# Finish stage: whole rounding operations of two tiles alternate on DVE, each tile's last three a step later; PE makes all gates of a tile first; scales in two buffers

## The chip, the cores and the metric

One Trainium2 chip, one of its cores. The metric is the device time of one launch in microseconds (us); lower is better. The engines are PE (TensorE, matrix products), DVE (VectorE), ACT (ScalarE), POOL (GpSimd) and SP (SyncE, which here only issues DMAs). Each runs its own instructions in program order and waits on semaphores for the others.

## The reference, cut to what matters

The kernel computes two blocks on 8 x 1024 tokens of width 128. The change is in the last of them, in the feed-forward branch with rounding to FP4:

```python
def fp4_quant_dequant(x):                 # blocks of 16 along the last dim
    scale = jnp.max(jnp.abs(xb), axis=-1, keepdims=True) / 6.0
    scale = jnp.maximum(scale, jnp.float32(1e-12))
    xn = xb / scale
    idx = jnp.searchsorted(_MID, jnp.abs(xn))
    q = _GRID[idx] * jnp.sign(xn) * scale
...
gate = fp4_linear(x, w_gate)              # 128 -> 352
y = fp4_linear(x, w_up)                   # 128 -> 352
h = jax.nn.silu(gate) * y
return fp4_linear(h, w_down)              # rounds h, then 352 -> 128
...
o = o * jax.lax.rsqrt(jnp.mean(o * o, axis=-1, keepdims=True) + EPS) * rms_w
o = o.reshape(B, L, P) @ Wo
...
x = x + _L1_attn_ref(...) + _L1_ffn_ref(...)
```

## The kernel before

The kernel is a row of passes, each a block of instructions for every engine with a barrier behind it. Two matter here: `delta_pass`, the recurrence of the attention branch over 32 chunks, and `finish_pass`, which makes the feed-forward branch, normalises the attention's output `o` and adds all up. `finish_pass` goes over 16 tiles of 512 tokens, each of four sub-tiles of 128.

What one tile `t` needs in `finish_pass`, by the names of the code:

- SP `load`: brings `x_in` (256 KB, the rounded input) and `o_in` (256 KB); `store` writes `result` out.
- PE `up_proj`: for each of four sub-tiles one product for the gate (bank `fin_g`) and one for the up-projection (bank `fin_u`). `turn_h`: twelve transposes of the rounded hidden values `hid_f` into `fin_h`. `project`: 20 products into `fin_f` (`acc`, the attention output, three pieces of `hT`).
- ACT `silu`: copies gate and up out of the banks, sub-tile by sub-tile. `size_h`: absolute value and a shifted ReLU, which find the values that round more coarsely. `copy_h`: `fin_h` to `hT`. `square_o`, and `finish`: `fin_f` to `result`.
- DVE: `join` (gate times up), `max_h`, `scale_h`, `invert_h`, `divide_h`, `negate_h`, then the "last three" `add_h`, `subtract_h`, `multiply_h`; for `o` `sum_o`, `mean_o`, `divide_o`, `back_o`.
- POOL `invert_o`: a power of -1/2 over 16 columns.

`sweep(engine, tiles, stages)` sets the order by hand. Its stages are pairs (lag, function): in step `s` the engine runs, in the order of the list, each function for tile `s - lag`. Steps 0 to 3 and the last two are written out, the rest is a loop of two steps per pass. SP's list is

```python
sweep(sp, TILES, [(0, load), (2, store)])
```

so that in its queue the load for tile `s` stands ahead of the store of tile `s - 2`, and the load for tile `s + 1` behind that store. `store` waits for `finish` on ACT, `finish` for `project` on PE. `up_proj` waits for `x_in` of its tile; there are two `x_in` buffers.

In the kernel before, `divide_h`, `add_h`, `subtract_h`, `multiply_h` and `size_h` each work in two halves of a tile (2 x 352 = 704 columns), and each tile's DVE work is done in one step. The feed-forward work of tiles 0 and 1 begins earlier: their `up_proj` and `silu` run in earlier passes, and their rounding beside the last chunks of `delta_pass` (`ffn_beside` on DVE; two `size_h` in and behind ACT's `step`).

Of the kernel before, what the change touches and what calls it, by code (L numbers as in the profile page):

```python
# [24 lines left out]
ALU = mybir.AluOpType  # L25
ACT = mybir.ActivationFunctionType
# [1719 lines left out]
def delta_pass(nc, w, kept, ffn, grams):  # L1746

    with ExitStack() as ctx:
# [62 lines left out]
        def _(block):  # L1811
# [123 lines left out]
            def _(act):  # L1935
# [20 lines left out]
                def step(k):  # L1956
# [29 lines left out]
                for k in range(CHUNKS):  # L1986
                    if k % CG == 0 and k // CG + 3 < GROUPS:
                        set_eye(k // CG + 3)
                    step(k)
                for h in range(2):  # L1990
                    ffn.size_h(act, 1, 1, h)

            @block.vector
            def _(dve):
# [52 lines left out]
                def ffn_beside(k):  # L2047

                    if k == CHUNKS - 8:
                        ffn.join(dve, 0, 0)  # L2050
                    if k == CHUNKS - 7:
                        ffn.max_h(dve, 0, 0)
                        ffn.scale_h(dve, 0, 0)
                        ffn.invert_h(dve, 0, 0)
                    if k == CHUNKS - 6:
                        ffn.divide_h(dve, 0, 0, 0)
                        ffn.divide_h(dve, 0, 0, 1)
# [24 lines left out]

# [45 lines left out]
class Ffn:  # L2128
# [38 lines left out]

# [16 lines left out]

    def size_h(self, act, t, u, h):
        act.wait_ge(self.h_scaled, 2 * t + h + 1)
        if not (isinstance(t, int) and t == 0):
            act.wait_ge(self.h_ready, 2 * (t - 1) + h + 1)
        act.activation(self.half(self.size, h), self.half(self.hid[u], h), ACT.Abs).then_inc(self.h_sized, 1)
        act.wait_ge(self.h_sized, 2 * t + h + 1)  # L2190
        act.activation(self.half(self.over, h), self.half(self.size, h), ACT.Relu, scale=FP4_SHIFT,
                       bias=self.minus_c[:, 0:1]).then_inc(self.h_over, 1)
# [19 lines left out]
    def invert_h(self, dve, t, u):
        dve.wait_ge(self.h_chain, 4 * t + 2)
        dve.reciprocal(self.h_inv[:, :], self.h_scale[:, :]).then_inc(self.h_chain, 1)

    def negate_h(self, dve, t, u):
        dve.wait_ge(self.h_chain, 4 * t + 3)
        dve.tensor_scalar(self.h_scale[:, :], self.h_scale[:, :], -1.0, None, ALU.mult).then_inc(self.h_chain, 1)

    def divide_h(self, dve, t, u, h):  # L2220
        dve.wait_ge(self.h_chain, 4 * t + 3)
        x = self.grouped(u, h)
        dve.tensor_tensor(x, x, self.spread(self.h_inv, h), ALU.mult).then_inc(self.h_scaled, 1)
# [7 lines left out]
    def subtract_h(self, dve, t, u, h):  # L2231
        dve.wait_ge(self.round_chain, 4 * t + 1 + h)
        x = self.half(self.hid[u], h)
        dve.scalar_tensor_tensor(x, self.half(self.over, h), FP4_SHIFT * FP4_ONE, x, ALU.add, ALU.subtract)\
           .then_inc(self.round_chain, 1)
# [25 lines left out]
def not_begun(stage, *parts):  # L2261

    def run(t, u):
        if not (isinstance(t, int) and t < BEGUN):
            stage(t, u, *parts)
    return run


def finish_pass(nc, w, kept, ffn, out):

    with ExitStack() as ctx:
# [28 lines left out]
        def _(block):  # L2300
# [28 lines left out]
            def _(pe):  # L2329
# [13 lines left out]
                def project(t, u):  # L2343
# [4 lines left out]
                    for j in range(SUBS):  # L2348
# [4 lines left out]
                        for c, (at, n) in enumerate(FCH):  # L2353
# [3 lines left out]

                sweep(pe, TILES, [(2, turn_h), (0, not_begun(up_proj, (0, 1))), (2, project),
                                  (0, not_begun(up_proj, (2, 3)))])

            @block.scalar
            def _(act):
# [20 lines left out]
                def finish(t, u):  # L2383
# [4 lines left out]
                act.wait_ge(ffn.c_set, 1)  # L2388
                sweep(act, TILES, [(1, square_o), (2, copy_h), (0, not_begun(silu, (0, 1))),
                                   (1, not_begun(size_h)), (2, finish), (0, not_begun(silu, (2, 3)))])  # L2390

            @block.vector
            def _(dve):
# [40 lines left out]

                def divide_h(t, u, h):
                    ffn.divide_h(dve, t, u, h)

                def add_h(t, u, h):
                    ffn.add_h(dve, t, u, h)

                def subtract_h(t, u, h):
                    ffn.subtract_h(dve, t, u, h)

                def multiply_h(t, u, h):
                    ffn.multiply_h(dve, t, u, h)
# [30 lines left out]
```

## Time and profile before

| | us |
|---|---|
| median of 3 runs (lowest, highest) | 1419.21 (1418.76 to 1421.84) |
| profiled execution, its own time | 1419.16 |
| its span, first to last instruction | 1417.3 |
| busy in the span: PE / DVE / ACT / POOL | 1261.3 / 1234.6 / 901.4 / 153.5 |
| mean granted clock of PE, whole span | 0.963 of full speed |

The profiled execution took 1.86 us more than its span, and its time is within 0.1 us of the median. An engine's busy time counts its data instructions alone. [...]

### The profile page before, as it was taken

What the parts mean: (1) busy time and instruction counts of PE and PEld (TensorE: products, weight loads), DVE (VectorE), ACT (ScalarE), POOL (GpSimd) and SP (SyncE); (2) the same over time, 40 slices, a digit from 0 to 9 for tenths busy, and PEclk for the clock granted to TensorE, in tenths of its full rate; (3) what the DMA queues carried; (4) which work ended last, traced back from release to release, by engine and by line L of the source; (5) the groups of instructions that cost most, each with busy time, mean ns of one, the idle gap of its engine ahead of it and who ended that gap; (6) DMA issues with size and microseconds to landing.
All of it is one profiled execution on the core that took longest, in us unless ns stands there. A gap on an engine that the chain in (4) does not pass through costs nothing. (4 is left out here: it accounts for less than half of the span.)

```text
span 1417.3 us, 48537 instructions
## 1 busy us (share of the span) xinstructions
PE 1261.3 (89%) x18856; PEld 998.3 (70%) x18856; DVE 1234.6 (87%) x2664; ACT 901.4 (64%) x1665; POOL 153.5 (11%) x99
## 2 busy tenths in 40 slices
PE   5899979999999999999999699996588886888886
PEld 4666756777777777777777588885587776667765
DVE  6777539999999999999999699994899996699996
ACT  3675228877777777777777588875044324577774
POOL 3341000000000000000001223231000000312211
PEclk9899999999999999999999899998599998999998
DMA  9000004444443444444433045456277643221220
GB/s 250 20 1 1 8 22 105 120 124 124 120 120 120 120 120 119 120 119 119 121 121 110 19 148 163 149 175 201 70 214 219 204 145 95 73 67 46 65 67 23
DMA packets 148706, 153.98 MB, mean 109 GB/s; under 512 B 11713, under 2 KB 102177, under 8 KB 148641
## 3 DMA queue, kind: packets, MB, share of 16 engines
q1 hardware_dynamic: 141760, 148.10, 35.8%
q10 hardware_dynamic: 6880, 5.10, 1.1%
q8 instruction: 30, 0.49, 0.1%
q14 instruction: 36, 0.29, 0.1%
HBM read 114.88 MB, written 34.08 MB: 105 GB/s over the span
## 5 line engine op out<-in xcount | busy, mean ns | idle before, releaser
L1231 ACT ACTIVATE glu_a<-moe_a,b1s 128x512 f32<-128x512 f32 x256 | 176.3, 689 | 118.5 <-PE moe_a L1131 70.9
L1284 DVE TENSOR_TENSOR glu_a<-glu_a,gate_row 128x512 f32<-128x512 f32 x256 | 174.6, 682 | 0.1
L1308 DVE TENSOR_TENSOR a_lo<-glu_a,a_hi 128x512 fp32r<-128x512 f32 x192 | 130.9, 682 | 3.1 <-PE moe_y L1159 3.1
L1129 PE MATMUL moe_a<-x_hi,w_hi 128*128 128x512 f32 x256 | 129.1, 504 | 4.7 <-DVE w_lo L1293 4.7
L1207 ACT ACTIVATE a_hi<-glu_a 128x512 fp32r<-128x512 f32 x192 | 120.3, 627 | 3.5 <-DVE glu_a L1284 3.2
L1131 PE MATMUL moe_a<-x_hi,w_lo 128*128 128x512 f32 x256 | 100.5, 392 | 0.0
L1130 PE MATMUL moe_a<-x_lo,w_hi 128*128 128x512 f32 x256 | 100.4, 392 | 0.0
L1130 PE MATMUL moe_b<-x_lo,w_hi 128*128 128x512 f32 x256 | 100.2, 391 | 0.0
L1131 PE MATMUL moe_b<-x_hi,w_lo 128*128 128x512 f32 x256 | 100.2, 391 | 0.0
L1129 PE MATMUL moe_b<-x_hi,w_hi 128*128 128x512 f32 x256 | 100.1, 391 | 0.0
L1236 ACT ACTIVATE keyT<-moe_b,b1s 128x512 f32<-128x512 f32 x128 | 88.3, 690 | 0.6 <-PE moe_b L1131 0.6
L1236 ACT ACTIVATE b_raw<-moe_b,b1s 128x512 f32<-128x512 f32 x128 | 87.8, 686 | 0.0
L1276 DVE SCALAR_TENSOR_TENSOR glu_a<-glu_a,keyT 128x512 f32<-128x512 f32 x128 | 87.3, 682 | 0.1
L1276 DVE SCALAR_TENSOR_TENSOR glu_a<-glu_a,b_raw 128x512 f32<-128x512 f32 x128 | 87.2, 681 | 0.0
L2305 POOL TENSOR_TENSOR o_inv<-o_m,minus_half 128x16 f32<-128x16 f32 x16 | 46.3, 2896 | 373.3 <-DVE o_m L2403 373.3
L479 POOL TENSOR_TENSOR rs<-stats_var,minus_half 128x60 f32<-128x60 f32 (+1 forms) x2 | 11.0, 5504 | 656.8 <-DVE stats_var L471 656.8
L2015 DVE TENSOR_TENSOR solve_prod<-lower,tinv 128x60 f32<-128x60 f32 (+15 forms) x248 | 74.4, 335 | 7.7 <-ACT tinv L1939 7.0
L1157 PE MATMUL moe_y<-a_hi,w_hi 128*128 128x512 f32 x192 | 76.0, 396 | 4.9 <-DVE a_lo L1308 4.9
L1666 PE MATMUL prj<-nT_hi,conv_hi 128*128 128x512 f32 x192 | 78.7, 410 | 1.6 <-DVE nT_lo L1549 1.6
L1667 PE MATMUL prj<-nT_lo,conv_hi 128*128 128x512 f32 x192 | 77.1, 402 | 0.0
L1668 PE MATMUL prj<-nT_hi,conv_lo 128*128 128x512 f32 x192 | 77.0, 401 | 0.0
L1129 PEld LDWEIGHTS moe_a<-x_hi,w_hi 128*128 128x128 f32 x256 | 48.3, 189 | 39.4 <-issue 16.6
(317 smaller groups left out, 3296.6 us busy)
## 6 DMA issues: line engine op xcount, KB each, us to landing
gate_row<-gate_scratch SPq DMA_DIRECT2D x256, 256.0 KB, 3.3
kq_in<-kq_scratch SPq DMA_DIRECT2D x32, 256.0 KB, 2.7
kqg_in<-kq_scratch SPq DMA_DIRECT2D x28, 256.0 KB, 2.9
acc<-in_L_attn_inputs SPq DMA_DIRECT2D x8, 512.0 KB, 6.6
kq_scratch<-q_out SPq DMA_DIRECT2D x16, 256.0 KB, 2.3
xq_scratch<-qT SPq DMA_DIRECT2D x16, 256.0 KB, 2.1
v_scratch<-v_rows SPq DMA_DIRECT2D x16, 256.0 KB, 2.4
k_scratch<-k_out SPq DMA_DIRECT2D x16, 256.0 KB, 2.8
```

What stands on the lines that cost most here:

```text
L1129: pe.matmul(bank[:, :], w1_hi[:, e, s, :], hi, start=True, stop=False)
L1130: pe.matmul(bank[:, :], w1_hi[:, e, s, :], lo, start=False, stop=False)
L1131: return pe.matmul(bank[:, :], w1_lo[:, e, s, :], hi, start=False, stop=True)
L1207: act.activation(a_hi[i % 3][:, :], glu_a[e % 4][:, :], ACT.Copy).then_inc(a_hi_ready, 1)
L1231: act.activation(glu_a[e % 4][:, :], ps_a[u][:, :], ACT.Gelu_apprx_sigmoid, bias=w["b1"][:, 0, e:e + 1]).then_inc(a_glu, 1)
L1236: act.activation(b_raw[u][:, :], ps_b[u][:, :], ACT.Identity, bias=w["b1"][:, 1, e:e + 1])\
L1276: dve.scalar_tensor_tensor(a, a, GLU_LIMIT, b_raw[u][:, :], ALU.min, ALU.mult)\
L1284: dve.tensor_tensor(a, a, gate_row[e % 4][:, :], ALU.mult).then_inc(weighted, 1)
L1308: dve.tensor_tensor(a_lo[i % 2][:, :], glu_a[e % 4][:, :], a_hi[i % 3][:, :], ALU.subtract)\
L1666: pe.matmul(by_batch(bank), hi, nT_hi[u][:, :, shifted], start=start, stop=False)
L1667: pe.matmul(by_batch(bank), hi, nT_lo[u][:, :, shifted], start=False, stop=False)
L1668: return pe.matmul(by_batch(bank), lo, nT_hi[u][:, :, shifted], start=False, stop=stop)
```

## The change

1. The halves go: `size_h`, `divide_h`, `add_h`, `subtract_h`, `multiply_h` work on a whole tile (1408 columns) in one instruction each (ACT: two), with semaphore counts to match.
2. DVE's order in `finish_pass`: the last three and `divide_o`, `back_o` of a tile move to the step after (lag 2), and alternate with the first operations of the next tile.
3. `h_scale` gets a second buffer, since two tiles are now under way in it.
4. PE's order: all four sub-tiles of `up_proj` stand first in a step, then `turn_h` and `project` of the tile two back. Before, `turn_h` came first, and `project` stood between the halves of `up_proj`.
5. ACT's order: all of `silu`, then `copy_h`, `square_o` (a step earlier), `size_h`, `finish`.
6. In `delta_pass` the rounding of tiles 0 and 1 is spread over the last chunks in another way, and `size_h` of tile 0 comes as one piece behind chunk 27.

SP's and POOL's lists are not changed.

```diff
@@ delta_pass, ACT
-                    if k in (CHUNKS - 5, CHUNKS - 4):
-                        ffn.size_h(act, 0, 0, k - (CHUNKS - 5))
+                    if k == CHUNKS - 5:
+                        ffn.size_h(act, 0, 0)
...
-                for h in range(2):
-                    ffn.size_h(act, 1, 1, h)
+                ffn.size_h(act, 1, 1)
@@ delta_pass, DVE
                     if k == CHUNKS - 4:
                         ffn.join(dve, 1, 1)
-                        ffn.add_h(dve, 0, 0, 0)
+                        ffn.add_h(dve, 0, 0)
                     if k == CHUNKS - 3:
-                        ffn.add_h(dve, 0, 0, 1)
-                        ffn.subtract_h(dve, 0, 0, 0)
-                        ffn.subtract_h(dve, 0, 0, 1)
+                        ffn.max_h(dve, 1, 1)
+                        ffn.subtract_h(dve, 0, 0)
+                        ffn.scale_h(dve, 1, 1)
                     if k == CHUNKS - 2:
-                        ffn.multiply_h(dve, 0, 0, 0)
-                        ffn.multiply_h(dve, 0, 0, 1)
-                        ffn.max_h(dve, 1, 1)
+                        ffn.multiply_h(dve, 0, 0)
+                        ffn.invert_h(dve, 1, 1)
+                        ffn.negate_h(dve, 1, 1)
+                        ffn.divide_h(dve, 1, 1)
                     if k == CHUNKS - 1:
-                        ffn.scale_h(dve, 1, 1)
-                        ffn.invert_h(dve, 1, 1)
...
+                        ffn.add_h(dve, 1, 1)
+                        ffn.subtract_h(dve, 1, 1)
+                        ffn.multiply_h(dve, 1, 1)
@@ class Ffn
-        self.h_scale, self.h_inv = sb("h_scale", [P, SUBS * self.NB]), sb("h_inv", [P, SUBS * self.NB])
+        self.h_scale = [sb(f"h_scale{i}", [P, SUBS * self.NB]) for i in range(2)]
+        self.h_inv = sb("h_inv", [P, SUBS * self.NB])
...
-    def add_h(self, dve, t, u, h):
-        dve.wait_ge(self.h_over, 2 * t + h + 1)
-        x = self.half(self.hid[u], h)
-        dve.scalar_tensor_tensor(x, self.half(self.over, h), FP4_SHIFT * FP4_ONE, x, ALU.add, ALU.add)\
+    def add_h(self, dve, t, u):
+        dve.wait_ge(self.h_over, t + 1)
+        x = self.hid[u][:, :, :]
+        dve.scalar_tensor_tensor(x, self.over[:, :, :], FP4_SHIFT * FP4_ONE, x, ALU.add, ALU.add)\
...
@@ finish_pass, PE
-                sweep(pe, TILES, [(2, turn_h), (0, not_begun(up_proj, (0, 1))), (2, project),
-                                  (0, not_begun(up_proj, (2, 3)))])
+                sweep(pe, TILES, [(0, not_begun(up_proj, range(SUBS))), (2, turn_h), (2, project)])
@@ finish_pass, ACT
-                sweep(act, TILES, [(1, square_o), (2, copy_h), (0, not_begun(silu, (0, 1))),
-                                   (1, not_begun(size_h)), (2, finish), (0, not_begun(silu, (2, 3)))])
+                sweep(act, TILES, [(0, not_begun(silu, range(SUBS))), (2, copy_h), (0, square_o),
+                                   (1, not_begun(size_h)), (2, finish)])
@@ finish_pass, DVE
-                sweep(dve, TILES, [(1, not_begun(join)), (1, sum_o), (1, not_begun(max_h)), (1, mean_o),
-                                   (1, not_begun(scale_h)), (1, not_begun(invert_h)), (1, not_begun(divide_h, 0)),
-                                   (1, not_begun(divide_h, 1)), (1, not_begun(negate_h)), (1, divide_o), (1, back_o),
-                                   (1, not_begun(add_h, 0)), (1, not_begun(add_h, 1)), (1, not_begun(subtract_h, 0)),
-                                   (1, not_begun(subtract_h, 1)), (1, not_begun(multiply_h, 0)),
-                                   (1, not_begun(multiply_h, 1))])
+                sweep(dve, TILES, [(2, divide_o), (1, not_begun(join)), (1, sum_o), (2, back_o), (2, not_begun(add_h)),
+                                   (1, not_begun(max_h)), (2, not_begun(subtract_h)), (1, not_begun(scale_h)),
+                                   (1, mean_o), (2, not_begun(multiply_h)), (1, not_begun(invert_h)),
+                                   (1, not_begun(negate_h)), (1, not_begun(divide_h))])
```

PE, before, where step 2 of `finish_pass` goes over into step 3 (the first row is the end of `project` of tile 0; `fin_g` and `fin_u` are `up_proj`, `fin_h` is `turn_h`, `fin_f` is `project`):

```order
L2354 MATMUL fin_f<-wds,hT 128x128 x3
L2174 MATMUL fin_g<-wgu,x_in 128x352
L2174 MATMUL fin_u<-wgu,x_in 128x352
L2174 MATMUL fin_g<-wgu,x_in 128x352
L2174 MATMUL fin_u<-wgu,x_in 128x352
L2339 MATMUL fin_h<-ident,hid_f 128x128 x8
L2339 MATMUL fin_h<-ident,hid_f 96x128 x4
L2174 MATMUL fin_g<-wgu,x_in 128x352
L2174 MATMUL fin_u<-wgu,x_in 128x352
L2174 MATMUL fin_g<-wgu,x_in 128x352
L2174 MATMUL fin_u<-wgu,x_in 128x352
L2349 MATMUL fin_f<-acc,ident 128x128
```

The four products ahead of `fin_h` belong to tile 2, whose `x_in` has long been read by the first half; the four behind it belong to tile 3. Now, at the same place:

```order
L2341 MATMUL fin_f<-wds,hT 128x128 x3
L2162 MATMUL fin_g<-wgu,x_in 128x352
L2162 MATMUL fin_u<-wgu,x_in 128x352
L2162 MATMUL fin_g<-wgu,x_in 128x352
L2162 MATMUL fin_u<-wgu,x_in 128x352
L2162 MATMUL fin_g<-wgu,x_in 128x352
L2162 MATMUL fin_u<-wgu,x_in 128x352
L2162 MATMUL fin_g<-wgu,x_in 128x352
L2162 MATMUL fin_u<-wgu,x_in 128x352
L2326 MATMUL fin_h<-ident,hid_f 128x128 x8
L2326 MATMUL fin_h<-ident,hid_f 96x128 x4
L2336 MATMUL fin_f<-acc,ident 128x128
```

All eight products between `project` of one tile and `turn_h` of the next now belong to the new tile, and stand ahead of `turn_h`.

DVE, before, the tile of the last step that runs all its operations (from `sum_o`; `x2` are two halves):

```order
L2397 TENSOR_REDUCE o_m<-o_sq 128x16
L2204 TENSOR_REDUCE h_scale<-hid_f 128x88
L2403 SCALAR_TENSOR_TENSOR o_m<-q_norm,o_m 128x16
L2209 TENSOR_SCALAR h_scale<-h_scale 128x88
L2214 RECIPROCAL h_inv<-h_scale 128x88
L2223 TENSOR_TENSOR hid_f<-hid_f,h_inv 128x704 x2
L2218 TENSOR_SCALAR h_scale<-h_scale 128x88
L2411 TENSOR_TENSOR o_rows<-o_in,o_inv 128x512
L2417 STREAM_TRANSPOSE oN<-o_rows 128x512
L2228 SCALAR_TENSOR_TENSOR hid_f<-h_over,hid_f 128x704 x2
L2234 SCALAR_TENSOR_TENSOR hid_f<-h_over,hid_f 128x704 x2
L2241 TENSOR_TENSOR hid_f<-hid_f,h_scale 128x704 x2
```

Now, the step of the same tile, from its `join` on; `back_o`, `add_h`, `subtract_h` and `multiply_h` in it are those of the tile before:

```order
L2185 TENSOR_TENSOR hid_f<-gated,lifted 128x1408
L2382 TENSOR_REDUCE o_m<-o_sq 128x16
L2402 STREAM_TRANSPOSE oN<-o_rows 128x512
L2215 SCALAR_TENSOR_TENSOR hid_f<-h_over,hid_f 128x1408
L2191 TENSOR_REDUCE h_scale<-hid_f 128x88
L2221 SCALAR_TENSOR_TENSOR hid_f<-h_over,hid_f 128x1408
L2196 TENSOR_SCALAR h_scale<-h_scale 128x88
L2388 SCALAR_TENSOR_TENSOR o_m<-q_norm,o_m 128x16
L2228 TENSOR_TENSOR hid_f<-hid_f,h_scale 128x1408
L2201 RECIPROCAL h_inv<-h_scale 128x88
L2205 TENSOR_SCALAR h_scale<-h_scale 128x88
L2210 TENSOR_TENSOR hid_f<-hid_f,h_inv 128x1408
```

`divide_h` is now the last of a step, and `multiply_h`, for which `turn_h` waits, stands four rows from its end.

## Rows read from the trace of the kernel before

**Rows 1.** Busy time by stretch (finish stage): us, busy of each engine, PEclk, DMA.

```profile
1257.00:1270.00 13.00, 10.77 (x70) 8.73 (x69) 12.58 (x18) 9.33 (x17) 2.90 (x1) 1.00 0.20 61
1206.00:1403.00 197.00, 162.06 (x992) 130.97 (x992) 180.75 (x245) 134.61 (x244) 46.34 (x16) 0.96 0.20 58
```

**Rows 2.** Timeline, DVE: start us, us, engine line op out<-in xcount [idle before <-releaser].

```profile
1245.00 1.68 DVE L2241 TENSOR_TENSOR hid_f<-hid_f,h_scale 128x704 f32<-128x704 f32 x2
...
1266.46 0.69 DVE L2411 TENSOR_TENSOR o_rows<-o_in,o_inv 128x512 f32<-128x512 f32 x1 [0.27 <-POOL o_inv L2305]
...
1272.74 1.62 DVE L2197 TENSOR_TENSOR hid_f<-gated,lifted 128x1408 f32<-128x1408 f32 x1
...
1402.49 1.69 DVE L2241 TENSOR_TENSOR hid_f<-hid_f,h_scale 128x704 f32<-128x704 f32 x2
```

**Rows 3.** Timeline, one step and its neighbour: PE, ACT, SP's queue (SPq).

```profile
1268.60 0.58 ACT L2386 ACTIVATE result<-fin_f 128x512 f32<-128x512 f32 x1
...
1269.39 0.40 SPq L2321 DMA_DIRECT2D out<-result  x1
...
1270.05 0.35 SPq L2315 DMA_DIRECT2D x_in<-xq_scratch  x1
...
1272.88 1.53 PE L2339 MATMUL fin_h<-ident,hid_f 128*128 128x128 f32 x12 [2.30 <-DVE hid_f L2241]
...
1273.57 1.56 ACT L2381 ACTIVATE hT<-fin_h 128x512 f32<-128x512 f32 x3 [1.98 <-PE fin_h L2339]
1274.14 0.30 PEld L2174 LDWEIGHTS fin_g<-wgu,x_in 128*128 128x128 f32 x2
...
1281.63 0.58 ACT L2386 ACTIVATE result<-fin_f 128x512 f32<-128x512 f32 x1
...
1283.36 0.34 SPq L2315 DMA_DIRECT2D x_in<-xq_scratch  x1
```

**Rows 4.** Timeline, the first steps of the finish stage: SPq, PE, ACT.

```profile
1203.16 0.94 SPq L2317 DMA_DIRECT2D o_in<-o_scratch  x2
...
1208.03 0.86 PE L2174 MATMUL fin_g<-wgu,x_in 128*128 128x352 f32 x2 [2.04 <-DMA x_in<-xq_scratch]
...
1212.30 0.49 PE L2349 MATMUL fin_f<-acc,ident 128*128 128x128 f32 x2 [1.64 <-DVE oN L2417]
...
1216.87 0.76 PE L2174 MATMUL fin_g<-wgu,x_in 128*128 128x352 f32 x2
1217.07 0.60 ACT L2386 ACTIVATE result<-fin_f 128x512 f32<-128x512 f32 x1 [5.90 <-PE fin_f L2354]
...
1218.12 0.50 SPq L2315 DMA_DIRECT2D x_in<-xq_scratch  x1
...
1219.24 1.47 PE L2339 MATMUL fin_h<-ident,hid_f 128*128 128x128 f32 x12
...
1221.31 0.86 PE L2174 MATMUL fin_g<-wgu,x_in 128*128 128x352 f32 x2 [0.59 <-DMA x_in<-xq_scratch]
```

**Rows 5.** Waits of SP's queue, finish stage: waiter <- releaser, us in total, times, longest.

```profile
SPq L2321 <- ACT result L2386: 176.7, 16, 13.8
```

**Rows 6.** DMA issues of the finish stage: count, KB each, median us to landing.

```profile
x_in<-xq_scratch SPq DMA_DIRECT2D x14, 256.0 KB, 3.0
```

**Rows 7.** Busy time by stretch, as in rows 1: a step and the run's end.

```profile
1231.00:1244.00 13.00, 10.71 (x63) 9.05 (x64) 12.16 (x17) 8.09 (x15) 2.90 (x1) 0.87 0.17 48
1404.80:1411.50 6.70, 5.97 (x28) 5.53 (x27) 0.00 (x0) 1.79 (x3) 0.00 (x0) 0.50 0.01 2
```

**Rows 8.** Timeline, PE: the last tile's `turn_h`.

```profile
1404.23 2.42 PE L2339 MATMUL fin_h<-ident,hid_f 128*128 128x128 f32 x12 [4.77 <-DVE hid_f L2241]
```

**Rows 9.** Timeline, ACT and DVE: rounding of tiles 0 and 1 in the recurrence's last chunks.

```profile
1175.85 0.79 ACT L2189 ACTIVATE h_size<-hid_f 128x704 f32<-128x704 f32 x1
...
1178.11 0.39 ACT L1961 ACTIVATE mid<-dl_m 128x256 f32<-128x256 f32 x1 [0.55 <-PE dl_m L1900]
...
1195.45 0.79 ACT L2189 ACTIVATE h_size<-hid_f 128x704 f32<-128x704 f32 x1 [0.47 <-ACT o_buf L1970]
...
1201.19 1.69 DVE L2241 TENSOR_TENSOR hid_f<-hid_f,h_scale 128x704 f32<-128x704 f32 x2
```

More of the change, by code:

```diff
@@ L2055, in ffn_beside @@
                     if k == CHUNKS - 6:
-                        ffn.divide_h(dve, 0, 0, 0)
-                        ffn.divide_h(dve, 0, 0, 1)
+                        ffn.divide_h(dve, 0, 0)
                         ffn.negate_h(dve, 0, 0)
@@ L2183, in silu, with size_h @@
             act.activation(self.lifted[u][:, j, :], banks[1][j % 2][:, 0:FFN], ACT.Copy).then_inc(self.up_copied, 1)
-    def size_h(self, act, t, u, h):
-        act.wait_ge(self.h_scaled, 2 * t + h + 1)
+    def size_h(self, act, t, u):
+        act.wait_ge(self.h_scaled, t + 1)
         if not (isinstance(t, int) and t == 0):
[L2188 to L2191, printed above, removed]
+            act.wait_ge(self.h_ready, t)
+        act.activation(self.size[:, :, :], self.hid[u][:, :, :], ACT.Abs).then_inc(self.h_sized, 1)
+        act.wait_ge(self.h_sized, t + 1)
+        act.activation(self.over[:, :, :], self.size[:, :, :], ACT.Relu, scale=FP4_SHIFT,
                        bias=self.minus_c[:, 0:1]).then_inc(self.h_over, 1)
@@ L2201, in max_h @@
         dve.wait_ge(self.joined, t + 1)
-        if not (isinstance(t, int) and t == 0):
-            dve.wait_ge(self.h_ready, 2 * t)
-        dve.tensor_reduce(self.h_scale[:, :], self.flat(u).rearrange("p (g k) -> p g k", k=FP4), AX, ALU.max,
+        wait_free(dve, self.h_ready, t, 1)
+        dve.tensor_reduce(self.h_scale[u][:, :], self.flat(u).rearrange("p (g k) -> p g k", k=FP4), AX, ALU.max,
                           apply_absolute_value=True).then_inc(self.h_chain, 1)
@@ L2208, in scale_h @@
         dve.wait_ge(self.h_chain, 4 * t + 1)
-        dve.tensor_scalar(self.h_scale[:, :], self.h_scale[:, :], 1.0 / 6.0, 1e-12, ALU.mult, ALU.max)\
+        dve.tensor_scalar(self.h_scale[u][:, :], self.h_scale[u][:, :], 1.0 / 6.0, 1e-12, ALU.mult, ALU.max)\
            .then_inc(self.h_chain, 1)
@@ L2213, in invert_h @@
         dve.wait_ge(self.h_chain, 4 * t + 2)
-        dve.reciprocal(self.h_inv[:, :], self.h_scale[:, :]).then_inc(self.h_chain, 1)
+        dve.reciprocal(self.h_inv[:, :], self.h_scale[u][:, :]).then_inc(self.h_chain, 1)
     def negate_h(self, dve, t, u):
         dve.wait_ge(self.h_chain, 4 * t + 3)
-        dve.tensor_scalar(self.h_scale[:, :], self.h_scale[:, :], -1.0, None, ALU.mult).then_inc(self.h_chain, 1)
-    def divide_h(self, dve, t, u, h):
+        dve.tensor_scalar(self.h_scale[u][:, :], self.h_scale[u][:, :], -1.0, None, ALU.mult).then_inc(self.h_chain, 1)
@@ L2221, in divide_h @@
+    def divide_h(self, dve, t, u):
         dve.wait_ge(self.h_chain, 4 * t + 3)
[L2222 to L2228 removed]
+        x = self.grouped(u)
+        dve.tensor_tensor(x, x, self.spread(self.h_inv), ALU.mult).then_inc(self.h_scaled, 1)
@@ L2229, in add_h, with subtract_h @@
+    def add_h(self, dve, t, u):
+        dve.wait_ge(self.h_over, t + 1)
+        x = self.hid[u][:, :, :]
+        dve.scalar_tensor_tensor(x, self.over[:, :, :], FP4_SHIFT * FP4_ONE, x, ALU.add, ALU.add)\
            .then_inc(self.round_chain, 1)
[L2231 to L2234, printed above, removed]
+    def subtract_h(self, dve, t, u):
+        dve.wait_ge(self.round_chain, 2 * t + 1)
+        x = self.hid[u][:, :, :]
+        dve.scalar_tensor_tensor(x, self.over[:, :, :], FP4_SHIFT * FP4_ONE, x, ALU.add, ALU.subtract)\
@@ L2235, in subtract_h, with multiply_h @@
            .then_inc(self.round_chain, 1)
-    def multiply_h(self, dve, t, u, h):
-        dve.wait_ge(self.round_chain, 4 * t + 3 + h)
+    def multiply_h(self, dve, t, u):
+        dve.wait_ge(self.round_chain, 2 * t + 2)
         dve.wait_ge(self.h_chain, 4 * t + 4)
-        x = self.grouped(u, h)
-        dve.tensor_tensor(x, x, self.spread(self.h_scale, h), ALU.mult).then_inc(self.h_ready, 1)
+        x = self.grouped(u)
+        dve.tensor_tensor(x, x, self.spread(self.h_scale[u]), ALU.mult).then_inc(self.h_ready, 1)
@@ L2366, in size_h @@
                 def size_h(t, u):
-                    for h in range(2):
-                        ffn.size_h(act, t, u, h)
+                    ffn.size_h(act, t, u)
                 def square_o(t, u):
@@ L2433, in negate_h, with divide_h, add_h, subtract_h @@
                     ffn.negate_h(dve, t, u)
[L2435 to L2445, printed above, removed]
[L2447 to L2452 removed]
+                def divide_h(t, u):
+                    ffn.divide_h(dve, t, u)
+                def add_h(t, u):
+                    ffn.add_h(dve, t, u)
+                def subtract_h(t, u):
+                    ffn.subtract_h(dve, t, u)
+                def multiply_h(t, u):
+                    ffn.multiply_h(dve, t, u)
+                sweep(dve, TILES, [(2, divide_o), (1, not_begun(join)), (1, sum_o), (2, back_o), (2, not_begun(add_h)),
+                                   (1, not_begun(max_h)), (2, not_begun(subtract_h)), (1, not_begun(scale_h)),
+                                   (1, mean_o), (2, not_begun(multiply_h)), (1, not_begun(invert_h)),
+                                   (1, not_begun(negate_h)), (1, not_begun(divide_h))])
 _INS = ["L0_attn_inputs", "L0_attn_key_param_tokens", "L0_attn_value_param_tokens", "L0_ffn_norm_scale", "L0_ffn_wg",
```

22 lines of the change are left out of this document (5 added, 17 removed).

## The prediction

> **What bounds the kernel now.** I read the busy time by stretch first, since only the end of the run is touched. From 1206 to 1403 us DVE is busy for 180.75 of 197 us, and in a single step for 12.58 of 13.00, while PE and ACT have slack [rows 1]. So DVE sets the pace of the finish stage. DVE's timeline gives that pace: the last operation of a step starts at 1245.00 and, twelve steps later, at 1402.49, so a step takes 157.49 / 12 = 13.12 us [rows 2]. Its one regular wait is 0.27 us for POOL ahead of `divide_o` [rows 2]; two halves take 1.69 us where a whole tile (`join`) takes 1.62 [rows 2].
>
> Then I read the engines that are not the bound, for what each is waiting for. PE is idle 2.30 us ahead of `turn_h`, until DVE's `multiply_h` [rows 3]. SP's queue waits 176.7 us in 16 waits for `result`, ACT's copy [rows 5]: it stands at a store nearly all the time, and the load of the next `x_in` is queued behind that store. Today this is covered: the load is issued at 1270.05, lands in a median of 3.0 us [rows 6], and its first product follows at 1274.14, behind `turn_h` [rows 3]. PE doesn't wait for it.
>
> **DVE's part of the change.** Four pairs of halves become four whole operations: 4 x (1.69 - 1.62) = 0.3 us less in a step. `divide_o` comes a step after its `mean_o`, with `multiply_h` and `divide_h` (1.6 us each) and the reciprocal between them, more than POOL's 2.90 us [rows 1], so the wait of 0.27 us goes. DVE's step becomes 13.12 - 0.3 - 0.27 = 12.6 us. The second `h_scale` buffer costs no time. If DVE stayed the bound, this would be the gain.
>
> **PE's part, and SP behind it.** `up_proj` of tile s + 1 now follows `project` of tile s - 2 directly on PE, with nothing between. But its `x_in` is loaded behind the store of tile s - 2, which waits for `finish`, which waits for that very `project`. The cover, `turn_h` and the wait ahead of it, now stands behind `up_proj` on PE. So these follow each other in one ring, and none can overlap another:
>
> - `turn_h` to the end of `copy_h`: 1272.88 to 1273.57 + 1.56 = 1275.13, 2.25 us [rows 3]; 0.1 us more to the first product.
> - `project` to the start of ACT's copy: 1212.30 to 1217.07, 4.77 us [rows 4].
> - start of that copy to the issue of the next `x_in`, with the store between: 1268.60 to 1270.05 is 1.45, 1281.63 to 1283.36 is 1.73 (the loop's turn lies in it) [rows 3]; 1.6 us.
> - issue of `x_in` to a product that waits for it: 1218.12 to 1221.31, 3.19 us [rows 4].
> - `up_proj`, now eight products in a row: four take 1216.87 to 1219.24 = 2.37 us [rows 4], so 4.73 us. `turn_h` is queued behind them, and ACT's `silu` keeps pace.
>
> The sum is 2.25 + 0.1 + 4.77 + 1.6 + 3.19 + 4.73 = 16.6 us for each tile, against DVE's 12.6. The ring is the new bound, by 4.0 us, and what DVE saved becomes waiting.
>
> **The clock in the ring.** PE is idle in it from the end of `project` to the landing: 1.6 + 3.19 = 4.8 us in each step. Before, the thirteen 13-us stretches from 1231 to 1400 show a granted clock of 1.00 in nine and of 0.87 in four, of which the first is shown [rows 7]; PE was idle for some 2 us in each. One such fall costs (1 - 0.87) x 13 = 1.7 us of PE's work. [...] I take a fall in each step at 2.0 us.
>
> [...]
>
> **ACT and the recurrence's end.** Half a `size_h` takes from 1175.85 to 1178.11 - 0.55 = 1177.56, 1.7 us [rows 9]; a whole one takes between that and 3.4 us, and I take 3.0, since columns rather than starts should make up most of it. In `delta_pass` ACT's `mid` at 1178.11 then comes at 1178.85, 0.75 us late. At the end, from the start of `size_h` at 1195.45 to the end of `multiply_h` at 1201.19 + 1.69 = 1202.88 it was 7.43 us [rows 9]; now it is 3.0 + 3 x 1.62 = 7.9, 0.4 us more. Together the finish stage begins 1.2 us later, with bounds of -0.8 and +2.0.
>
> **The sum.** It is made against the profiled execution, 1419.16 us, its span of 1417.3 and 1.86 around it; the median is 0.05 us off it.
>
> - The stage begins at 1203.16 [rows 4] + 1.2 = 1204.4. The first `x_in` is used 1208.03 - 1203.16 = 4.87 us later [rows 4], and `up_proj` of tile 2 takes 4.73 + 2.0. The first `turn_h` starts at 1216.0 (before: 1203.2).
> - Thirteen rounds of the ring, to `turn_h` of tile 13: 13 x (16.6 + 2.0) = 242. That is 1458.
> - Then no `up_proj` is left, and `turn_h` of tile 14 waits for DVE: `copy_h` 2.3, `square_o` 0.6 (as the 512-column copy [rows 3]), `size_h` 3.0, and from `add_h` to `multiply_h` four whole operations and two small ones, 6.8: 12.7 us. Tile 15: 2.3 + 3.0 + 3 x 1.62 = 10.2. That is 1481.
> - From the last `turn_h` to the end 1417.3 - 1404.23 = 13.1 us [rows 8]: 1494. With 1.86 around the span: **1496 us**, 5% slower.
>
> **The rivals.**
>
> - *The ring binds, but the clock mostly stays up.* The nine steps at 1.00 speak for it, the longer gap against it. [...]
> - *DVE stays the bound: faster.* This is what the DVE order alone would give: 15 steps x 0.55 us less, 1.2 us more ahead of them, 1412 us. For it speaks DVE's 12.58 of 13.00. It needs `x_in` on chip when `project` ends; the time from ACT's copy to the waiting product, 4.8 us, would have to shrink to 0.8. SP's list, unchanged, is against it.
> - *The ring is shorter than I add up, and comes out near 13.1 us: no change, 1419.* It would need 3.5 us less, more than the whole landing of `x_in` (3.0) [rows 6].
> - *Each fall costs 3 us or more, or a further wait joins the ring:* 14 us more, 1510 us and above. The 6.7 us at 0.50 speak for it, but a third of that stretch held waits and copies.
>
> **How the numbers follow.** Ring with a fall in nearly each step, 1484 to 1510 us: 68%. Ring with the clock mostly up, 1466 to 1484: 18%. Above 1510: 8%. Faster, around 1412: 4%. Unchanged: 2%. The predicted time is that of the first. The range 1470 to 1510 leaves out the cases above, the two on the other side and the lowest part of the second. A measurement of this kernel can tell some 0.2%, 2.8 us, from no change: faster 0.04, same 0.02, slower 0.94.
>
> **What the new profile would show.** In the ring: steps of 16 to 20 us; PE's `fin_g` waiting for the DMA of `x_in` for some 4 to 5 us in each of 13 steps, where it waited twice; SP's store, the load right behind it, and the first `fin_g` some 3.2 us after that; DVE idle some 4 us or more a step, ahead of `join` or `add_h`; no wait for POOL. For the clock: a PEclk of about 0.8 to 0.9 in each step and 0.50 at the start of `up_proj`; 1.00 would show that I was wrong there. For the recurrence: the stage's first DMA issue at about 1204.4. I would be wrong as a whole if PE found `x_in` landed, that is, if the load were issued ahead of the store of the tile whose `project` has just ended.

## The result: 5.3% slower, by a ring of waits through SP's queue

The changed kernel takes 1495.27 us (median of 4 runs, 1493.99 to 1495.72) against 1420.48 us before (4 runs, 1418.76 to 1421.84): ratio 1.0527, 95% interval 1.0511 to 1.0543. Predicted were 1496 us and a range of 1470 to 1510. The profiled execution took 1493.99 us, its span 1492.3 us.

**Busy time.** The view by stretch of the changed kernel, in the windows of [rows 1] and then over the whole ring (us, busy of PE, of PEld, which is PE's loading of weights, of DVE, ACT and POOL, the granted clock PEclk, DMA share, GB/s):

```profile
1206.00:1403.00 197.00, 136.92 (x697) 103.46 (x698) 122.08 (x134) 92.59 (x157) 46.73 (x12) 0.85 0.16 45
1257.00:1270.00 13.00, 8.27 (x38) 6.00 (x37) 9.48 (x10) 4.12 (x8) 4.22 (x1) 0.87 0.21 61
...
1215.80:1458.60 242.80, 168.66 (x886) 128.80 (x885) 156.23 (x167) 115.42 (x194) 54.70 (x14) 0.87 0.15 42
```

From 1206 to 1403 us DVE was busy for 180.75 us before and is now busy for 122.08. PE fell from 162.06 to 136.92. No engine is near full any more, so look for waits.

**Waits.** The groups of waits of the changed kernel from 1205 us on (waiter <- releaser: us in total, times, longest):

```profile
PE fin_g L2162 <- DMA x_in<-xq_scratch: 76.1, 14, 13.8
DVE hid_f L2185 <- PE fin_h L2326: 68.5, 13, 9.1
...
DVE o_rows L2396 <- POOL o_inv L2292: 12.3, 16, 3.0
```

The same view of SP's queue, against [rows 5]:

```profile
SPq L2308 <- ACT result L2371: 250.4, 16, 17.6
```

PE now waits for `x_in` ahead of all 14 tiles that still have an `up_proj`. DVE's `join` (L2185) waits 13 times, 5.3 us in the mean; its releaser is named as `turn_h`, which stands behind `up_proj` on PE. And SP stands at its store for 250.4 us where it was 176.7.

**One round.** The timeline of the changed kernel, all engines (start us, us, engine line op, [idle before <-releaser]):

```profile
1297.45 0.60 ACT L2371 ACTIVATE result<-fin_f 128x512 f32<-128x512 f32 x1 [1.79 <-PE fin_f L2341]
1298.26 0.40 SPq L2308 DMA_DIRECT2D out<-result  x1
1298.92 0.35 SPq L2302 DMA_DIRECT2D x_in<-xq_scratch  x1
1300.50 1.63 DVE L2228 TENSOR_TENSOR hid_f<-hid_f,h_scale 128x1408 f32<-128x1408 f32 x1
1300.65 4.22 POOL L2292 TENSOR_TENSOR o_inv<-o_m,minus_half 128x16 f32<-128x16 f32 x1 [15.21 <-DVE o_m L2388]
1301.94 1.53 PE L2162 MATMUL fin_g<-wgu,x_in 128*128 128x352 f32 x2 [4.65 <-DMA x_in<-xq_scratch]
1305.00 0.69 DVE L2396 TENSOR_TENSOR o_rows<-o_in,o_inv 128x512 f32<-128x512 f32 x1 [0.49 <-POOL o_inv L2292]
1308.32 1.47 PE L2326 MATMUL fin_h<-ident,hid_f 128*128 128x128 f32 x12
1308.95 1.56 ACT L2366 ACTIVATE hT<-fin_h 128x512 f32<-128x512 f32 x3
1309.98 1.63 DVE L2185 TENSOR_TENSOR hid_f<-gated,lifted 128x1408 f32<-128x1408 f32 x1 [4.29 <-PE fin_h L2326]
1310.71 0.48 PE L2336 MATMUL fin_f<-acc,ident 128*128 x2 [0.92 <-ACT hT L2366]
1315.59 0.60 ACT L2371 ACTIVATE result<-fin_f 128x512 f32<-128x512 f32 x1 [1.79 <-PE fin_f L2341]
1317.34 0.34 SPq L2302 DMA_DIRECT2D x_in<-xq_scratch  x1
1320.91 1.53 PE L2162 MATMUL fin_g<-wgu,x_in 128*128 128x352 f32 x2 [5.47 <-DMA x_in<-xq_scratch]
```

Read it as a circle: `result` copied, store, the next `x_in` issued (1298.92), its first product (1301.94), all of `up_proj`, `turn_h` (1308.32), `copy_h`, `project`, `result` again (1315.59). `multiply_h` of the tile that `turn_h` takes began at 1300.50, so its operands lie ready from 1302.13 on, 6.2 us before PE comes to them. [rows 3] show the reverse: PE waited for DVE.

**The clock.** Busy time by stretch over parts of that round:

```profile
1294.70:1297.20 2.50, 2.50 (x24) 2.40 (x22) 1.51 (x1) 0.96 (x1) 0.00 (x0) 1.00 0.00 0
1297.20:1302.00 4.80, 0.15 (x2) 0.07 (x1) 4.80 (x6) 0.60 (x1) 1.35 (x1) 0.97 0.54 160
1302.00:1305.50 3.50, 3.50 (x7) 2.15 (x8) 2.98 (x5) 0.93 (x2) 2.88 (x1) 0.56 0.02 5
1305.50:1308.30 2.80, 2.80 (x11) 1.71 (x10) 0.19 (x1) 2.23 (x5) 0.00 (x0) 1.00 0.00 0
```

PE works at 1.00, is idle for nearly all of 4.8 us, works at 0.56 for 3.5 us, and is back at 1.00. The first product of `up_proj` (its two rows are x2) takes 1.53 or 1.54 us in all 14 tiles; [rows 4] have 0.86 behind waits of 2.04 and 0.59. From its first product to `turn_h`, `up_proj` takes 6.2 to 7.6 us in these tiles, 6.78 in the mean.

### The profile page after: what moved, and what is told of

Same layout as the page of the kernel before. It is cut to its first block and busy times, and to the rows that moved or that the text cites. A ratio compares the mean times of both kernels' runs of the same rounds, so it can differ in the third digit from the quotient of the medians.

```text
span 1492.3 us, 48393 instructions
## 1 busy us (share of the span) xinstructions
PE 1285.4 (86%) x18856; PEld 1010.8 (68%) x18856; DVE 1229.5 (82%) x2600; ACT 895.8 (60%) x1633; POOL 170.1 (11%) x99
## 5 line engine op out<-in xcount | busy, mean ns | idle before, releaser
L2162 PE MATMUL fin_g<-wgu,x_in 128*128 128x352 f32 x112 | 60.1, 628 | 76.1 <-DMA x_in<-xq_scratch 76.1
L2292 POOL TENSOR_TENSOR o_inv<-o_m,minus_half 128x16 f32<-128x16 f32 x16 | 63.6, 3976 | 429.3 <-DVE o_m L2388 429.3
L2162 PEld LDWEIGHTS fin_g<-wgu,x_in 128*128 128x128 f32 x112 | 28.5, 269 | 93.2 <-issue 70.1
L2185 DVE TENSOR_TENSOR hid_f<-gated,lifted 128x1408 f32<-128x1408 f32 x16 | 26.0, 1624 | 68.5 <-PE fin_h L2326 68.5
```

The lines of the kernel that those rows point to most:

```text
L2162: pe.matmul(banks[a][j % 2][:, 0:FFN], self.x_in[u][:, P * j:P * j + P], self.w["wgu"][:, a, :], start=True, stop=True).then_inc(done, 1)
```

## The experiments

Unless said otherwise each is an edit of the changed kernel, and the ratio is against the kernel before on the same chip.

**1 and 2. The load taken out from behind the store.** The theory is the ring: it closes because SP's load of `x_in` stands behind the store of the tile whose `project` has just run. If so, the loss must turn into a gain when the load of `x_in` runs one step ahead of the load of `o_in` and of the store, and the same edit must do nothing to the kernel before, where PE did not wait for `x_in` in its steps.

```diff
-                def load(t, u):
+                def load_x(t, u):
                     ...
                         sp.dma_start(ffn.x_in[u][:, :], kept["xq"][:, cols]).then_inc(ffn.x_loaded[u], 16)
+
+                def load_o(t, u):
                     wait_free(sp, divided, t, 1)
                     ...
-                sweep(sp, TILES, [(0, load), (2, store)])
+                sweep(sp, TILES, [(0, load_x), (1, load_o), (3, store)])
```

> The changed kernel, with SP's list alone altered: the load of x_in runs one step ahead of the load of o_in and of the store, so that it is no longer queued behind the store of the tile whose project precedes it on PE. Theory (the ring of project, result copy, store, load, up_proj is the whole loss): PE's waits for x_in vanish, DVE sets the pace again with a step of about 12.6 us (its 12.2 us of work and 0.4 us for POOL), and the time falls from 1495 to about 1416 us, 0.2 to 0.4% below the kernel before. Rival (the order of PE, with all gates ahead of turn_h, or the alternation on DVE costs by itself): 1440 us or more with x_in long landed. Rival (the clock's fall is the main loss and stays): 1460 us or more.

> The kernel before, with the same alteration of SP's list as in the first run. Theory: there x_in was covered, so nothing changes: 1418 to 1421 us. Rival (an earlier load helps by itself, whatever PE's order): 1415 us or less.

Measured: 1414.05 us with the change (8 runs, 1411.96 to 1418.70; ratio 0.9947, 0.9932 to 0.9961), and 1421.21 us on the kernel before (10 runs; ratio 0.9997, 0.9982 to 1.0012), beside 1421.88 us of the kernel before itself. So SP's order alone is worth 81 us to the changed kernel (1495.27 - 1414.05; beside the two, the kernel before took 1420.48 and 1421.88), and nothing that can be told to the old one. In the first, PE waits for `x_in` once, at the stage's beginning, and its clock stays up (waits; busy by stretch; DVE's first and last `multiply_h` of eleven steps):

```profile
PE fin_g L2162 <- DMA x_in<-xq_scratch: 12.8, 1, 12.8
...
DVE o_rows L2398 <- POOL o_inv L2292: 12.3, 16, 3.0
```

```profile
1230.00:1380.00 150.00, 131.53 (x815) 104.31 (x816) 143.74 (x155) 107.84 (x181) 49.23 (x12) 1.00 0.21 61
```

```profile
1238.64 1.62 DVE L2228 TENSOR_TENSOR hid_f<-hid_f,h_scale 128x1408 f32<-128x1408 f32 x1
...
1377.11 1.63 DVE L2228 TENSOR_TENSOR hid_f<-hid_f,h_scale 128x1408 f32<-128x1408 f32 x1
```

DVE is the bound again, with a step of 138.47 / 11 = 12.59 us against 13.12. This trace is of an execution of 1418.70 us, the longest of the eight; 14.4 us lie behind its last `turn_h`, where experiment 4 below has 10.5, and that does not touch the step. The rival in which DVE sets the pace at 1412 us was this kernel, not the one that was given.

**3 and 4. Where POOL's power begins.** The wait for POOL is still there (12.3 us in 16): two waits of 3.0 us at the start, and 0.45 us in each other step, where it was 0.27. POOL's power takes 4.22 us beside `multiply_h` in place of 2.90. These two kernels take experiment 1 and move `mean_o`, which starts the power: in 3 right behind `back_o`, so that it starts beside `add_h`; in 4 behind `add_h`, beside the reduction `max_h`.

```diff
@@ 4, on experiment 1
                 sweep(dve, TILES, [(2, divide_o), (1, not_begun(join)), (1, sum_o), (2, back_o), (2, not_begun(add_h)),
-                                   (1, not_begun(max_h)), (2, not_begun(subtract_h)), (1, not_begun(scale_h)),
-                                   (1, mean_o), (2, not_begun(multiply_h)), (1, not_begun(invert_h)),
+                                   (1, mean_o), (1, not_begun(max_h)), (2, not_begun(subtract_h)),
+                                   (1, not_begun(scale_h)), (2, not_begun(multiply_h)), (1, not_begun(invert_h)),
                                    (1, not_begun(negate_h)), (1, not_begun(divide_h))])
```

> The first run, and mean_o on DVE moved up to stand right behind back_o, so that POOL's power starts some 5 us earlier. Theory: the wait of divide_o for POOL goes, DVE's step becomes 12.2 us and the time about 1411 us. POOL's power still starts beside an operation of DVE with two operands in SBUF (add_h) and takes 4.2 us as in the changed kernel, if that is what lengthens it. Rival (POOL's 4.2 us come from something else, such as the broadcast operand of multiply_h): 2.9 us here. Rival (something other than POOL sets the step): no gain over the first run.

> The first run, and mean_o moved to stand behind add_h and ahead of max_h, a reduction with one operand. Theory: as the run before, about 1411 us, but POOL's power starts beside the reduction and takes 2.9 us. Rival (POOL's power is slow beside any DVE work of this length): 4.2 us here too.

Measured: 1410.95 us (ratio 0.9924, 0.9898 to 0.9950) and 1410.40 us (ratio 0.9922, 0.9896 to 0.9947). In both the regular wait is gone; of experiment 4, by waits, by POOL's line and by one DVE step:

```profile
DVE o_rows L2398 <- POOL o_inv L2292: 6.0, 2, 3.0
```

```profile
L2292 POOL TENSOR_TENSOR o_inv<-o_m,minus_half x16: 2893/2894/2904, 1211.6 to 1383.7; 128x16 f32<-128x16 f32 x16
```

```profile
1285.99 1.61 DVE L2191 TENSOR_REDUCE h_scale<-hid_f 128x88 f32<-128x1408 f32 x1
1286.16 2.89 POOL L2292 TENSOR_TENSOR o_inv<-o_m,minus_half 128x16 f32<-128x16 f32 x1 [9.25 <-DVE o_m L2390]
1287.52 1.61 DVE L2221 SCALAR_TENSOR_TENSOR hid_f<-h_over,hid_f 128x1408 f32<-128x1408 f32 x1
...
1293.20 0.68 DVE L2398 TENSOR_TENSOR o_rows<-o_in,o_inv 128x512 f32<-128x512 f32 x1
1293.80 1.62 DVE L2185 TENSOR_TENSOR hid_f<-gated,lifted 128x1408 f32<-128x1408 f32 x1
```

The middle row gives the shortest, median and longest of 16: 2.9 us each. The same view of experiment 3, with the power beside `add_h`, has 4.21 us as its median, and still no regular wait, since it starts early enough. Experiment 4 has the lowest median of this study, 0.8% below the kernel before. What 3 and 4 give over experiment 1, 3.1 and 3.6 us, is no more than their intervals can tell.

**5. The clock by itself.** Seven products, whose results nobody reads, stand behind `project` of each of tiles 0 to 13, so that PE works while it waits for `x_in`. Nothing else changes; the ring stays.

```diff
+                def keep_busy(t, u):
+                    if isinstance(t, int) and t >= TILES - 2:
+                        return
+                    for i in range(7):
+                        pe.matmul(ps_h[i % 2][:, 0:FFN], w["ident"][:, :], w["wgu"][:, i % 2, :], start=True, stop=True)
-                sweep(pe, TILES, [(0, not_begun(up_proj, range(SUBS))), (2, turn_h), (2, project)])
+                sweep(pe, TILES, [(0, not_begun(up_proj, range(SUBS))), (2, turn_h), (2, project), (2, keep_busy)])
```

> The changed kernel, and seven products on PE behind each project (of tiles 0 to 13), which only fill the wait for x_in (about 4.1 us of 4.8) and write to a bank whose content has been copied. Nothing that the output needs is left out or changed. Theory (each step of the ring pays 16.6 us at 2.4 GHz and about 2 us for the fall of the clock): PEclk stays at 1.00 in the steps, a step takes 16.6 to 16.9 us, the time is about 1468 to 1473 us. Rival (the clock costs little, the ring itself is 18.6 us long): 1490 us or more. Rival (products behind project delay up_proj): above 1495 us.

Measured: 1472.56 us (2 runs; ratio 1.0356, 1.0318 to 1.0394). Busy by stretch, the filler (each product is two rows, so seven are x14) with the product behind it, and the first and the fourteenth `turn_h`:

```profile
1230.00:1440.00 210.00, 189.91 (x1031) 142.35 (x1030) 150.75 (x159) 116.89 (x194) 50.72 (x12) 1.00 0.16 45
```

```profile
1217.82 1.47 PE L2326 MATMUL fin_h<-ident,hid_f 128*128 128x128 f32 x12
...
1290.45 4.31 PE L2350 MATMUL fin_h<-wgu,ident 128*128 128x352 f32 x14
...
1295.26 0.85 PE L2162 MATMUL fin_g<-wgu,x_in 128*128 128x352 f32 x2 [0.50 <-DMA x_in<-xq_scratch]
...
1435.18 1.47 PE L2326 MATMUL fin_h<-ident,hid_f 128*128 128x128 f32 x12
```

With the clock at 1.00 a round takes (1435.18 - 1217.82) / 13 = 16.72 us; without the filler it is (1458.57 - 1215.78) / 13 = 18.68. The clock costs 1.96 us a round, and `up_proj` is where: it takes 4.83 us in these rounds, against a mean of 6.78. Of the 74.8 us lost 22.7 come back. That is less than 13 x 1.96 = 25.5, because this trace is 2.0 us later at the first `turn_h` and takes 1.8 us longer behind that of tile 13. The other 52 us are the ring itself and what lies around it.

**6 and 7. Which part needs which.** In 6 the kernel before gets item 4 with `silu` first on ACT; in 7 the changed kernel gets back the PE order of before, with ACT's list to match. (SP's list is that of before in both.)

```diff
@@ 6, on the kernel before
-                sweep(pe, TILES, [(2, turn_h), (0, not_begun(up_proj, (0, 1))), (2, project),
-                                  (0, not_begun(up_proj, (2, 3)))])
+                sweep(pe, TILES, [(0, not_begun(up_proj, range(SUBS))), (2, turn_h), (2, project)])
...
+                sweep(act, TILES, [(0, not_begun(silu, range(SUBS))), (2, copy_h), (1, square_o),
+                                   (1, not_begun(size_h)), (2, finish)])
@@ 7, on the changed kernel
-                sweep(pe, TILES, [(0, not_begun(up_proj, range(SUBS))), (2, turn_h), (2, project)])
+                sweep(pe, TILES, [(2, turn_h), (0, not_begun(up_proj, (0, 1))), (2, project),
+                                  (0, not_begun(up_proj, (2, 3)))])
...
+                sweep(act, TILES, [(2, copy_h), (0, square_o), (1, not_begun(size_h)), (0, not_begun(silu, (0, 1))),
+                                   (2, finish), (0, not_begun(silu, (2, 3)))])
```

> The kernel before with item 4 and the matching order of ACT alone (all of up_proj and silu first, then turn_h and copy_h); DVE's order and halves, SP's list and delta_pass as before. Theory: PE's order closes the ring without any change on DVE, steps of 17 to 20 us, 1485 to 1500 us. Rival (the ring needs DVE's later multiply_h): below 1450 us.

> The changed kernel with PE's order of before (turn_h, half of up_proj, project, half of up_proj) and on ACT copy_h, square_o, size_h, half of silu, finish, half of silu; SP's list as it is. Theory: turn_h and half of up_proj cover the load again, PE waits for x_in in two or three steps at most, DVE sets the pace: 1412 to 1420 us. Rival (DVE's alternation is what costs): 1440 us or more.

Measured: 1545.00 us (2 runs; ratio 1.0865, 1.0824 to 1.0907) and 1543.49 us (4 runs; ratio 1.0864, 1.0828 to 1.0900). Both are slower than the whole change. For 6 the direction was expected and the size was not; for 7 the expectation missed outright. The waits of 6, and of 7:

```profile
DVE o_m L2396 <- ACT o_sq L2373: 129.1, 16, 10.8
PE fin_g L2174 <- DMA x_in<-xq_scratch: 111.4, 14, 13.1
```

```profile
PE fin_h L2326 <- DVE hid_f L2228: 131.1, 14, 9.9
DVE hid_f L2185 <- ACT lifted L2171: 130.6, 14, 10.8
```

In 6 the same wait of PE for `x_in` is there, so item 4, with `silu` first on ACT, closes the ring without any of DVE's changes. A round takes (1497.71 - 1215.33) / 13 = 21.72 us, 3.0 more than 18.68, because more stands in it: `square_o` follows `copy_h` on ACT, DVE's `sum_o` waits for it, and `finish` stands behind a `size_h` that waits for that DVE work. From `turn_h` to the copy of `result` it is 1344.31 to 1354.60, 10.3 us, against 7.3 above, which is the 3.0.

In 7 PE does not wait for `x_in` in a round; it is another ring. DVE has `join` of tile s ahead of `multiply_h` of tile s - 1. `join` needs the second half of `up_proj` (s), which stands behind `project` (s - 2) and `turn_h` (s - 2), and that waits for `multiply_h` (s - 2). DVE and PE then take turns (131.1 and 130.6 us of waiting). What I had overlooked, by this reading of the trace, is that item 2 needs a tile's gates early in a step, so item 4 belongs to it; and item 4 needs `x_in` early, which SP's list did not give.

**8. The ring made longer.** `o_in` is loaded ahead of `x_in`, so that one more issue stands in the ring.

```diff
                 def load(t, u):
                     cols = bass.ds(TILE * t, TILE)
+                    wait_free(sp, divided, t, 1)
+                    sp.dma_start(by_chunk(o_in[u][:, :]), chunks_of(kept["o"], t, u)).then_inc(o_loaded[u], 16)
                     if not (isinstance(t, int) and t < BEGUN):
                         ...
-                    wait_free(sp, divided, t, 1)
-                    sp.dma_start(by_chunk(o_in[u][:, :]), chunks_of(kept["o"], t, u)).then_inc(o_loaded[u], 16)
```

> The changed kernel with the two loads of a step in SP's list exchanged: o_in ahead of x_in, both still behind the store. It only lengthens the assumed ring: x_in is issued some 0.6 us later and shares the DMA engines with o_in. Theory (ring): each of 13 rounds is 0.6 to 1.0 us longer, the time 1503 to 1508 us. Rival (the steps are bound elsewhere and PE's waits for x_in only fill the time): 1495 us as before, with shorter waits elsewhere.

Measured: 1525.90 us (4 runs; ratio 1.0719, 1.0689 to 1.0749), 30.6 us over the changed kernel, and more than expected. Timeline, SP's queue and PE:

```profile
1205.43 8.63 SPq L2301 DMA_DIRECT2D o_in<-o_scratch  x3
...
1214.10 0.50 SPq L2304 DMA_DIRECT2D x_in<-xq_scratch  x1
...
1224.25 1.47 PE L2326 MATMUL fin_h<-ident,hid_f 128*128 128x128 f32 x12
...
1294.99 1.53 PE L2162 MATMUL fin_g<-wgu,x_in 128*128 128x352 f32 x2 [5.66 <-DMA x_in<-xq_scratch]
...
1486.23 1.47 PE L2326 MATMUL fin_h<-ident,hid_f 128*128 128x128 f32 x12
```

The span grew by 1523.8 - 1492.3 = 31.5 us in three parts. The first `x_in` now stands behind an `o_in` that waits for `divide_o` of tile 0, and `turn_h` begins at 1224.25 in place of 1215.78: 8.5 us, an end of the edit that I had not thought of. The `x_in` issued right behind `o_in` lands in a median of 3.0 us, against 2.9. A round takes (1486.23 - 1224.25) / 13 = 20.15 us, 1.47 us more, 19.1 us in 13 rounds. In the mean of these rounds PE's wait for `x_in` is 5.49 us against 4.79, and `up_proj` takes 7.56 us against 6.78, which makes 1.48. So half of the growth is the clock: in the round shown it stands at 0.65 over `up_proj` (1294.99 to 1302.38), against 0.75 from 1301.94 to 1308.32 above. What sets how long it stays low is not shown: in the changed kernel, `up_proj` took 7.58 us behind a wait of 4.50 and 6.38 behind one of 4.65. The rest, 3.9 us, lies behind the `turn_h` of tile 13: the last `turn_h` waits for 3.00 us here and runs slowly (2.82 us at a granted clock of 0.50, against 1.53 us at 1.00), and 14.3 us follow it in place of 10.5.

**9. The ring opened in another place.** The store is issued from ACT's queue behind `finish`; SP holds loads alone, in their old order.

```diff
-                def store(t, u):
...
-                sweep(sp, TILES, [(0, load), (2, store)])
+                sweep(sp, TILES, [(0, load)])
...
                     act.activation(result[u][:, :, :], ps_f[:, :, :], ACT.Copy).then_inc(final, 1)
+                    act.wait_ge(final, t + 1)
+                    act.dma_start(...)
```

> The changed kernel with the store of result issued from ACT's queue, right behind the copy, so that SP's list holds the loads alone; their order and PE's, DVE's and ACT's data work are as in the changed kernel. Theory (what counts is that x_in is not queued behind the store, whichever way): as the run with the load a step ahead, 1413 to 1417 us. Rival (it was the number of steps by which the load runs ahead that helped there): little gain, 1460 us or more.

Measured: 1416.16 us (5 runs; ratio 0.9962, 0.9948 to 0.9976). PE waits for `x_in` once, at the stage's beginning:

```profile
PE fin_g L2162 <- DMA x_in<-xq_scratch: 13.7, 1, 13.7
```

With the store's wait out of SP's queue the loss is gone, though the loads' own order is unchanged. So the loss comes from the store's wait ahead of the load, and not from the order of the loads or from the load itself.

## Why the prediction was right, and where a step of it was not

**What binds.** The ring was predicted with its six parts and is there with the same parts. `turn_h` to the end of `copy_h` is 2.19 us (predicted 2.25), from there to the first product of `project` 0.20 (0.1), `project` to the copy 4.88 (4.77), copy to issue 1.47 and 1.75 (1.6), issue to product 3.02 and 3.57 (3.19). Without the clock's part, in experiment 5, `up_proj` is 4.83 (4.73) and the round 16.72 us for the sum of 16.6. Experiments 1 and 9 open the ring in two places, and the loss goes each time.

**The clock.** I took a fall in each step at 2.0 us; experiment 5 gives 1.96 in the mean of 13 rounds, and all 14 tiles begin with a slow product (1.53 or 1.54 us, against 0.85 in the round of experiment 5 shown). That each step pays a fall was my estimate, and no run before showed it: four of the thirteen steps at 0.87 would have made 14 x 4/13 x 1.7 = 7 us, far from what was paid. That the size came so close is in part luck: 2.0 was a choice between 1.7 and 3.0, the latter being half of the 5.97 us of work at 0.50 in [rows 7], and single rounds pay from 1.4 to 2.75 (`up_proj` of 6.22 to 7.58 us less 4.83). The rival in which the clock mostly stays up is out. No run shows the frequency that the expectation of experiment 5 gives; the profile has the clock as a share of full speed, and it stood at 1.00 there from 1230 to 1440 us.

**The step that failed: "the wait of 0.27 us goes".** It stayed and grew to 0.45 us (0.49 in the round shown). I had set POOL's 2.90 us of [rows 1] against the DVE work between; the power takes 4.22 us in 13 of its 16 places, beside `multiply_h`. In the ring it cost nothing, for DVE then waits for PE anyway. Where DVE is the bound it is 0.4 us a step: 12.59 us in experiment 1, and 12.19 in experiment 4 (`multiply_h` at 1240.51 and, eleven steps on, at 1374.63).

**DVE's saving was mis-sized.** I priced it at 0.3 us a step for the halves. By experiment 4 it is 13.12 - 0.27 - 12.19 = 0.66 us. Counted from one start to the next, in the mean of the steps of both traces, the four operations that were halved save 0.40 us, and half of that is `add_h` alone (1.73 to 1.53). `divide_o` saves 0.12: it was followed by `back_o`, which needs its output, 0.72 us later (1266.46 to 1267.18), and is now followed by another tile's `join` after 0.60 (1293.20 to 1293.80). The small operations make up the rest. That it is the alternating which saves what lies beyond the halves is argued from such rows and not tried by itself. The forecast step of 12.6 us and experiment 1's 12.59 agree because the two errors cancel.

**The ends.** The stage's first issue is at 1204.36 (predicted 1204.4), the first `turn_h` at 1215.78 (1216.0), that of tile 13 at 1458.57 (1458). From there the timeline reads:

```profile
1458.57 1.47 PE L2326 MATMUL fin_h<-ident,hid_f 128*128 128x128 f32 x12
...
1470.56 2.82 PE L2326 MATMUL fin_h<-ident,hid_f 128*128 128x128 f32 x12 [4.87 <-DVE hid_f L2228]
...
1481.81 1.53 PE L2326 MATMUL fin_h<-ident,hid_f 128*128 128x128 f32 x12 [0.58 <-DVE hid_f L2228]
```

That is 12.0 us (12.7) and 11.25 us (10.2), and then 10.5 us to the end of the span where I took 13.1 from [rows 8]. The last `turn_h` waited for only 0.58 us, because `project` of the tile before (1474.11 to 1481.22), behind that wait of 4.87 us and at a granted clock of 0.64, ended late; the last `turn_h` itself ran at 1.00. In experiment 5 the last `turn_h` did wait, for 3.22 us, and 13.25 us followed. So the tail's term was 2.6 us too large, and 1.05 us of that came back one tile earlier, where `turn_h` of tile 14 itself took 2.82 us at a granted clock of 0.50; in experiment 5, where it took 1.53 at 1.00, 10.28 us followed it. This saving is chance as far as the forecast goes: behind the same wait of 4.87 us the last `turn_h` of experiment 8 did wait, for 3.00 us, and 14.3 followed.

**The recurrence.** `size_h` of tile 0 begins at 1176.15 and `mid` follows at 1178.94, against 1175.85 and 1178.11 in [rows 9]: 0.83 us later (predicted 0.75), of which 0.3 lies ahead of the edit. The end, from `size_h` at 1196.22 to the end of `multiply_h` at 1202.45 + 1.62, is 7.85 us (7.9).

## What to carry to other kernels

When one engine's list is put in a new order, go through the queues of the engines that were not touched: what was covered may be covered no longer. A load that stands behind a store in one in-order queue hangs on everything that the store waits for, and if that includes work which stands behind the consumer of the load before it, each round costs the sum of the parts and every engine idles (here 18.68 us a round, where DVE's step was 13.12). Before you set an order that needs loads early, give them a place ahead of the store, or another queue; and price an idle gap of PE with the slower products behind it (here 1.96 us a round behind a mean wait of 4.79), not only by its own length.

## What the runs showed of the hardware that was not expected

POOL's power over 128x16 takes 2.90 us when it starts beside DVE's reciprocal (the kernel before) and 2.89 us beside its reduction (experiment 4). It takes 4.22 us when it starts right behind the start of `multiply_h` (1300.65 against 1300.50), and 4.21 us behind that of `add_h` (experiment 3, 1285.22 against 1285.06); both of these read two tiles in SBUF. The added 1.32 us is nearly what was left of `multiply_h` then (to 1302.13, 1.48 us), and the same holds for `add_h` (1.45 us). So in these traces POOL's power is lengthened where it starts behind such an operation of DVE; by what is not shown. The other direction shows nothing of the kind: `subtract_h`, which also reads two tiles in SBUF, starts at 1287.52 in the midst of the power of experiment 4 (1286.16 to 1289.05) and still takes 1.61 us.
